# A graph network on one core: register loads of the scalar engine spread over the steps, layer 3's sums a group later, layer 2's one-hot columns read from memory

## Chip, cores and metric

The kernel runs on one core of a Trainium2 chip. The metric is device time in microseconds (us), the median of repeated runs. TensorE multiplies, VectorE and ScalarE work on tiles of 128 partitions, GpSimd issues the gathers, and SyncE issues the other transfers.

## What is computed

Four layers of a graph network on 6250 nodes of 256 features and 100,000 edges, sorted by their destination. Each layer adds its result to x:

```
h = relu(layernorm(x))
layer 0:  x += sum over 4 heads of softmax(leaky(...)) * (h W)[dst], first 6250 edges
layer 1:  x += segment_sum((h W)[src] * norm[edge], dst)
layer 2:  attention over edges, 8 heads of 32, then a feed-forward block
    scores = sum(q[dst] * (k[src] + (edge_attr We + be))) * scale * edge_weight
    ex = exp(scores - segment_max(scores, dst)[dst])
    out = segment_sum(ex / segment_sum(ex, dst)[dst] * v[src], dst)
layer 3:  graph attention, 8 heads
    alpha = leaky_relu(a_src[src] + a_dst[dst] + a_edge, 0.2)
    ea = exp(alpha - segment_max(alpha, dst)[dst]); weights = ea / den[dst]
    x = layernorm(x + segment_sum(xp[src] * weights, dst) + bias)
```

## The kernel before

All nodes' rows lie on the chip, 49 tiles of 128 nodes in `xr` ([128, 49 x 256]). The edges are walked in 832 **steps**. A step is 128 edges in a row and one tile of 128 destination nodes, so a block of edges that spans two tiles takes two steps. The kernel is a row of stages with a barrier between them: the tables of the walk, layer 0, then for layers 1, 2 and 3 a projection (TensorE, all nodes, table rows written to memory) and an edge loop. `layer1_edges` is the loop of layer 1, `attention_edges` that of layers 2 (`scored` is true) and 3.

In an edge loop GpSimd gathers, for each step, 128 rows of the table by source node (`got`, a ring of 32 steps in the attention loops, 8 in layer 1). VectorE compares the edges' destinations with a row of numbers, which gives a one-hot matrix `sel` (edges x nodes of the tile). TensorE multiplies `sel` with the rows and adds the product to one of four PSUM banks, one for each destination tile in work. ScalarE, at every step, copies the bank of the last tile out to `acc` and clears the bank after next. Which bank, and where in `acc`, differs from step to step with the data, so these engines load the numbers into registers (`offsets`): four steps at a time, ScalarE twelve registers at once, for the rows LAST, SLOT and CLEAR of `k.steps`.

Each engine's program is written out by hand in **ticks**: `body(it, u)` is tick u of a round of 32, and an operation on step t stands at tick t plus its lag. `quad(it, u, lag)` is work on four steps at once, `group(it, u, tick, back)` work on a group of G = 16 steps. Engines meet only at semaphores, and each runs its own ticks in order, so a wait holds back all that stands behind it. The attention loops go as follows, for the step or quad beginning at t, group b being steps 16b to 16b+15:

- tick t: SyncE loads the transposed one-hot `selt` (stored by layer 1); t+3: in layer 2 ScalarE widens it to fp32 in `tr` (L1348)
- t+5, t+6: TensorE fetches the destination's part per edge, `pq` (layer 2: q rows, L1302; layer 3: `a_dst`, three bf16 parts added up in PSUM, L1307)
- t+7 to t+10: in layer 2 VectorE adds the edge's part to the key (L1237), multiplies by pq twice (L1250) and sums (L1255)
- 16b+22 to 16b+33: the running maxima of group b, a chain of small operations of VectorE, TensorE and ScalarE (`maxima`). In layer 3 it begins with the logits (L1101). Its last result `fac` is the factor by which the open bank has to be rescaled
- 16b+32: ScalarE's exponential `ex` (L1358)
- t+34: VectorE builds `sel` (L1221) and the weighted rows `wgt` (L1224) of four steps, in rings of 16; this frees four slots of `got`, for which GpSimd waits
- 16b+38: VectorE rescales the open bank (L1213), after all sums of the group before
- t+38: TensorE's sum of step t (L1281); in layer 3 two matmuls of zeros ahead of each (L1279, `FILL`), on unused columns of the bank
- t+39: ScalarE's copy out (L1369) and clear (L1334)

`U, LAG, LATE = 2 * G, 40, 6` sets the last three lags. Layer 2's rings are cut out of `xr`, whose rows are stored before its projections and loaded back after the loop (`rows_kept`); layer 3's rings lie in a tile of their own, `le_room`.

## Time and profile before

| | us |
|---|---|
| median of 3 runs (5541.88 to 5553.52) | 5547.8 |
| profiled execution | 5557.9 |
| its span, first to last instruction | 5556.1 |
| layer 1's edge loop, 577 to 1665 | 1088 |
| layer 2's edge loop, 1908 to 3530 | 1622 |
| layer 3's edge loop, 4144 to 5410 | 1266 |

The profile is of one execution; times in it are from the start of its span. "Busy" is the time in which an engine executes instructions that are counted, without register loads and waits. POOL is GpSimd, DVE VectorE, ACT ScalarE, PE TensorE (PEld its weight loads) and SPq SyncE's queue. The clock is the one granted to TensorE, as a share of 2.4 GHz.

### The profile page before, as it was taken

How to read it: one execution, taken by the hardware profiler on the slowest of the kernel's cores; microseconds unless marked ns; L12 is line 12 of the kernel's file. 1: busy time of each engine (PE TensorE's matmuls, PEld its weight loads, DVE VectorE, ACT ScalarE, POOL GpSimd, SP SyncE). 2: the span in 40 equal slices, each digit the busy share in tenths (PEclk: the TensorE clock that was granted, in tenths of full speed). 3: DMA queues.
4: the chain of work that ended last, by engine and by line, in shares of the span. 5: the costliest groups of instructions: out<-in, count | busy, mean ns of one | idle time of the engine just before them, and what ended most of it. 6: DMA issues, size and time to landing. Idle time of an engine off the chain costs nothing. (4 is left out here: it accounts for less than half of the span.)

```text
span 5556.1 us, 101114 instructions
## 1 busy us (share of the span) xinstructions
PE 3654.7 (66%) x18328; PEld 2616.0 (47%) x18329; DVE 3300.9 (59%) x7103; ACT 2283.5 (41%) x6607; POOL 2913.2 (52%) x2871
## 2 busy tenths in 40 slices
PE   1033677777773877666666667489977777777770
PEld 0022455554552744444444444279964555555540
DVE  6434455555556588888888788362225555555559
ACT  2123445545542134444444444433334444444443
POOL 2143677777760265555555555140017666666646
PEclk9976899999886878888888898699988988888895
DMA  4321556566552465565555556200024444444431
GB/s 128 86 70 59 146 167 170 166 168 169 166 162 77 128 178 163 171 168 163 169 168 168 160 167 169 84 1 0 0 78 127 119 118 117 117 119 120 118 80 46
DMA packets 488061, 687.82 MB, mean 124 GB/s; under 512 B 196723, under 2 KB 361937, under 8 KB 487597
## 3 DMA queue, kind: packets, MB, share of 16 engines
q0 software_dynamic: 154832, 464.50, 30.5%
q1 hardware_dynamic: 333020, 221.40, 13.4%
q14 instruction: 183, 1.49, 0.1%
q8 instruction: 26, 0.43, 0.0%
HBM read 591.76 MB, written 95.43 MB: 124 GB/s over the span
## 5 line engine op out<-in xcount | busy, mean ns | idle before, releaser
L1068 POOL DMA_INDIRECT e_got<-t_kv,srct x832 | 905.6, 1088 | 674.5 <-DVE xr L1224 480.4
L1068 POOL DMA_INDIRECT e_got<-t_xp,srct x832 | 857.2, 1030 | 368.0 <-issue 239.3
L1369 ACT ACTIVATE acc<-e_sum x1664 | 646.5, 389 | 981.6 <-PE e_sum L1281 681.4
L669 POOL DMA_INDIRECT l_got<-t,srct x832 | 823.7, 990 | 253.6 <-PE l_sum L750 133.8
L750 PE MATMUL l_sum<-l_got,l_sel 128*128 128x256 f32 x1664 | 627.7, 467 | 290.6 <-DMA l_got<-t,srct 258.6
L1281 PE MATMUL e_sum<-xr 128*128 128x264 f32 x1664 | 597.4, 467 | 151.1 <-ACT e_sum L1334 110.6
L1334 ACT ACTIVATE e_sum<-e_zeros 128x264 f32 (+1 forms) x1672 | 653.6, 391 | 24.6 <-POOL e_zeros L1064 21.8
L1281 PE MATMUL e_sum<-le_room 128*128 128x264 f32 x1664 | 589.3, 440 | 0.0
L1302 PE MATMUL e_pq<-acc,xr 128*128 x1664 | 534.7, 453 | 72.9 <-DVE xr L1250 62.4
L799 ACT ACTIVATE acc<-l_sum x832 | 318.1, 382 | 539.1 <-PE l_sum L750 508.7
L1279 PE MATMUL e_sum<-e_idle 128*128 128x248 bf16 x1664 | 353.6, 299 | 244.4 <-ACT e_sum L1334 121.4
L750 PEld LDWEIGHTS l_sum<-l_got,l_sel 128*128 128x128 f32 x1664 | 284.0, 213 | 452.0 <-issue 447.9
L1281 PEld LDWEIGHTS e_sum<-xr 128*128 128x128 f32 x1664 | 319.1, 216 | 297.3 <-issue 255.1
L1302 PEld LDWEIGHTS e_pq<-acc,xr 128*128 128x128 f32 x1664 | 361.8, 229 | 204.5 <-issue 141.9
L719 DVE CAST l_turned<-l_pr 128x512 bf16<-128x512 f32 x208 | 143.8, 691 | 333.3 <-PE l_pr L768 308.5
L1063 POOL MEMSET e_idle<- 128x512 bf16 x2 | 1.0, 524 | 637.3 <-POOLq L1758 430.5
L784 ACT ACTIVATE l_sum<-l_zeros 128x256 f32 (+1 forms) x836 | 320.0, 383 | 11.5 <-POOL l_zeros L665 11.4
L1250 DVE TENSOR_TENSOR xr<-xr,e_pq 128x512 f32<-128x512 f32 x416 | 278.7, 676 | 66.8 <-PE e_pq L1302 56.6
L1237 DVE TENSOR_TENSOR xr<-e_got,xr 128x1024 f32<-128x1024 f32 x208 | 253.5, 1219 | 105.0 <-DMA e_got<-t_kv,srct 104.9
L1281 PEld LDWEIGHTS e_sum<-le_room 128*128 128x128 f32 x1664 | 292.7, 220 | 17.3 <-issue 0.3
L1279 PEld LDWEIGHTS e_sum<-e_idle 128*128 128x128 bf16 x1664 | 120.9, 103 | 365.1 <-issue 314.5
L596 PE MATMUL p_pj_t<-ident,p_pj_z 128*128 128x128 f32 x392 | 82.5, 296 | 305.4 <-ACT p_pj_z L569 303.6
(288 smaller groups left out, 6726.2 us busy)
## 6 DMA issues: line engine op xcount, KB each, us to landing
e_selt<-one_hot_rows SPq DMA_DIRECT2D x416, 128.0 KB, 2.9
l_ef<-in_edge_attr_dram SPq DMA_DIRECT2D x832, 32.0 KB
one_hot_rows<-l_turned SPq DMA_DIRECT2D x208, 128.0 KB
l_got<-t,srct POOLq DMA_INDIRECT x832
layer_edge_part<-l_ep SPq DMA_DIRECT2D x52, 256.0 KB
xr<-layer_edge_part SPq DMA_DIRECT2D x52, 256.0 KB, 3.8
e_got<-t_kv,srct POOLq DMA_INDIRECT x832
e_got<-t_xp,srct POOLq DMA_INDIRECT x832
```

The costliest lines, as they stand in the source:

```text
L669: pool.indirect_dma_start(got[:, t % R, :], None, table, bass.IndirectOffsetOnAxis(k.src[:, t:t + 1], 0)).then_inc(s_got[t % R], 16)
L750: nc.tensor.matmul(banks[:, ds(at[0][u % 4], D)], sel[:, u % 8, :], got[:, u % R, :], start=False, stop=True, skip_group_check=True).then_ ...
L784: clear = lambda at: nc.scalar.activation(banks[:, at], zeros[:, :], ACT.Copy).then_inc(s_clear, 1)
L799: nc.scalar.activation(k.acc[:, ds(at[1][u % 4], D)], banks[:, ds(at[0][u % 4], D)], ACT.Copy).then_inc(s_acc, 1)
L1068: pool.indirect_dma_start(got[:, t % U, :], None, table, bass.IndirectOffsetOnAxis(k.src[:, t:t + 1], 0)).then_inc(s_got[t % U // 4], 16)
L1237: nc.vector.tensor_tensor(prod[:, slot % 8:slot % 8 + 4, :].rearrange("p s (h c) -> p s h c", h=H), got[:, slot:slot + 4, 0:D].rearrange(" ...
L1250: nc.vector.tensor_tensor(two, two, pq[:, m * 512:m * 512 + 2 * D], ALU.mult).then_inc(s_mul, 1)
L1279: nc.tensor.matmul(banks[:, ds(own_bank[0][a % 4] + AW, 512 - AW)], idle[:, 0:P], idle[:, 0:512 - AW], start=False, stop=True, skip_group_ ...
L1281: nc.tensor.matmul(banks[:, ds(own_bank[0][a % 4], AW)], sel[:, a % 16, :], wgt[:, a % 16, :], start=False, stop=True, skip_group_check=Tr ...
L1302: last = nc.tensor.matmul(pq[:, 2 * n * D // 2:2 * n * D // 2 + D], one_hot, k.acc[:, ds(tile + AW, D)], start=True, stop=True)
L1334: clear = lambda at: nc.scalar.activation(banks[:, at], zeros[:, :], ACT.Copy).then_inc(s_clear, 1)
L1369: nc.scalar.activation(k.acc[:, ds(at[1][r % 4], AW)], banks[:, ds(at[0][r % 4], AW)], ACT.Copy).then_inc(s_acc, 1)
```

## The change

Three edits of the edge loops, and what they need:

1. ScalarE loads its registers in three batches of four at three different ticks of each four, and the ones for the clear after the copy has been issued (`Evictions`), in all three loops. `k.steps` gets four more columns for it. (`IN_PE` is 4, as before.)
2. Layer 3: LATE becomes 24 and the rings 32 steps, so a step's sum comes at t+56 and the rescaling at 16b+56; `fac` is doubled. The filler matmuls go. The three parts of `a_dst` lie side by side, one matmul of 24 columns in place of three of 8, and VectorE adds them up ("parts"). The rings now lie in `xr`, which is stored ahead of the projection and loaded with the parameters of the next stage.
3. Layer 2: LATE becomes 8 (sum at t+40, rescaling at 16b+40). Layer 1 also stores the one-hot columns as bf16 (`selb`, 208 stores of 128 KB); layer 2 loads them at tick t+24 and ScalarE widens them to `sel` at t+33, in place of VectorE's comparison.

```diff
+class Evictions:
+    def __init__(self, k, u0):
+        self.k, self.u0, self.at = k, u0, {}
+    def __call__(self, nc, s, r, row, begin):
+        back = (r - begin) % 4
+        if back == 0 or self.u0(r) or row not in self.at:
+            back = min(back, s) if isinstance(s, int) else back
+            top = (NT - 1) * AW if row == SLOT else (BANKS - 1) * 512
+            self.at[row] = r - back, offsets(nc, self.k.steps[row:row + 1, ds(s - back, 4)], mybir.EngineType.Activation, top)
+        first, values = self.at[row]
+        return values[r - first]
...
 def layer1_edges(nc, k, table, we, be_row, ef):      # SyncE, VectorE
+                        sp.dma_start(k.selb_dram.ap()[:, ds(f * (4 * P), 4 * P)],
+                                     selb[:, n, :, :].rearrange("p s c -> p (s c)")).then_inc(s_put[n], 16)
...
                         wait(dve, s_row, f - 1)
+                        wait(dve, s_put[u // 4 % 2], (it * (U // 8) + u // 8) * 32)
...
 def attention_edges(nc, tag, k, table, first, a_dst, room):
-    U, LAG, LATE = 2 * G, 40, 6
+    U = 2 * G
+    LATE, RING = (8, 16) if scored else (24, 32)
+    LAG = -(-(U + LATE + 1) // 4) * 4
...
+                    if scored and (q := quad(it, u, U - 8)):                     # SyncE
+                        f, slot, t = q
+                        n = slot // 4 % 4
+                        wait(sp, s_sel, f - 3)
+                        sp.dma_start(selb[:, n, :], k.selb_dram.ap()[:, ds(f * (4 * P), 4 * P)]).then_inc(s_selb[n], 16)
...
-                            nc.vector.tensor_tensor(per_step(lg[:, par, :]), last_cols(par),
-                                                    per_step(pq[:, par * 512:par * 512 + FW]), ALU.add).then_inc(s_stat, 1)
+                            nc.vector.tensor_reduce(
+                                per_step(lg[:, par, :]),
+                                pq[:, par * 512:par * 512 + 3 * FW].rearrange("p (s m h) -> p s h m", m=3, h=H), AX.X,
+                                ALU.add).then_inc(s_stat, 1)
+                            own(b, "parts")
+                            nc.vector.tensor_tensor(per_step(lg[:, par, :]), per_step(lg[:, par, :]), last_cols(par),
+                                                    ALU.add).then_inc(s_stat, 1)
...
-                    if g := group(it, u, LATE, 2):
+                    if g := group(it, u, LATE % G, 2 + LATE // G):
...
-                        wait(dve, s_mm, t - 12)
+                        wait(dve, s_mm, t + 4 - RING)
+                        if not scored:
                             nc.vector.tensor_tensor(sel[...], iota, drel, ALU.is_equal)
...
+                        if a % 4 == 0 and scored:                                # TensorE
+                            pe.wait_ge(s_sel, it * QB + a // 4 + 1)
                         pe.wait_ge(s_wgt, it * QB + a // 4 + 1)
-                        for n in range(FILL if not scored else 0):
-                            nc.tensor.matmul(banks[:, ds(own_bank[0][a % 4] + AW, 512 - AW)], idle[:, 0:P],
-                                             idle[:, 0:512 - AW], start=False, stop=True, skip_group_check=True)
...
-                                    for part_ in range(3):
-                                        last = nc.tensor.matmul(pq[:, o:o + H], one_hot, ...)
+                                    last = nc.tensor.matmul(pq[:, o:o + 3 * H], one_hot, a_dst[:, ds(tile * (3 * H), 3 * H)],
+                                                            start=True, stop=True)
...
+                    if scored and (q := quad(it, u, U + 1)):                     # ScalarE
+                        act.wait_ge(s_selb[n], 16 * (it * 2 + (u - U - 1) // G + 1))
+                        wait(act, s_mm, t + 4 - RING)
+                        nc.scalar.activation(sel[...], selb[:, n, :], ACT.Copy).then_inc(s_sel, 1)
...
-                        if r % 4 == 0 or u == 0:
-                            for n, row in enumerate((LAST, SLOT, CLEAR)):
-                                at[n] = offsets(nc, k.steps[row:row + 1, ds(s - r % 4, 4)], ...)
+                        last, slot = at(nc, s, r, LAST, 0), at(nc, s, r, SLOT, 1)
                         wait(act, s_mm, s)
                         wait(act, s_acc, s)
+                        nc.scalar.activation(k.acc[:, ds(slot, AW)], banks[:, ds(last, AW)], ACT.Copy).then_inc(s_acc, 1)
+                        clean = at(nc, s, r, CLEAR, 2)
                         act.wait_ge(s_clear, s + BANKS)
+                        clear(ds(clean, AW))
...
 def gnn_kernel(...):                                 # layer 3
+                        sp.dma_start(k.x_dram.ap(), xrv).then_inc(s_keep3, 16)
                 row_stats(nc, "p16", k, None)
...
-            with nc.sbuf_tensor("le_room", [P, ROOM], F32) as room:
-                attention_edges(nc, "e3", k, t_xp, 0, a_parts, room[:, :])
+            attention_edges(nc, "e3", k, t_xp, 0, a_parts, xrv)
...
-            load(nc, "ld5", [(b3[:, :], spread(bias3)), (g3[:, :], spread(gamma3)), (be3[:, :], spread(beta3))])
+            load(nc, "ld5", [(xrv, k.x_dram.ap()), (b3[:, :], spread(bias3)), (g3[:, :], spread(gamma3)), (be3[:, :], spread(beta3))])
```

## Rows read from the trace of the kernel before

**Rows 1.** Stretches of the three edge loops; busy time of each engine.

```profile
core 0: us, PE busy (x) PEld busy (x) DVE busy (x) ACT busy (x) POOL busy (x), PEclk, DMA share, GB/s
577.00:1665.00 1088.00, 803.13 (x3744) 560.02 (x3744) 560.62 (x1253) 541.70 (x1669) 823.97 (x833) 0.90 0.60 166
1908.00:3530.00 1622.00, 1114.19 (x3744) 736.99 (x3744) 1331.82 (x2289) 686.72 (x1982) 906.39 (x834) 0.85 0.58 165
4144.00:5410.00 1266.00, 941.62 (x6240) 639.57 (x6240) 658.52 (x1613) 571.27 (x1774) 858.02 (x834) 0.88 0.43 116
```

**Rows 2.** Grouped lines, layer 1: busy us, mean ns | idle before, released by.

```profile
L669 POOL DMA_INDIRECT l_got<-t,srct x832 | 823.7, 990 | 253.6 <-PE l_sum L750 133.8 <-issue 119.8
```

**Rows 3.** Grouped lines of layer 2's loop.

```profile
L1068 POOL DMA_INDIRECT e_got<-t_kv,srct x832 | 905.6, 1088 | 674.5 <-DVE xr L1224 480.4 <-issue 194.1
...
L1221 DVE TENSOR_TENSOR xr<-iota,drel 128x512 f32<-128x512 f32 x208 | 141.2, 679 | 56.0 <-ACT e_ex L1358 56.0
...
L1348 ACT ACTIVATE xr<-e_selt 128x512 f32<-128x512 bf16 x208 | 129.6, 623 | 29.3 <-PE e_pq L1302 26.3 <-DMA e_selt<-one_hot_rows 2.9
```

**Rows 4.** Waits in layer 2's loop: us in total, times, longest.

```profile
DVE xr L1237 <- DMA e_got<-t_kv,srct: 104.9, 81, 9.4
...
DVE xr L1221 <- ACT e_ex L1358: 56.0, 24, 3.1
```

**Rows 5.** Grouped lines of layer 3's loop.

```profile
L1068 POOL DMA_INDIRECT e_got<-t_xp,srct x832 | 857.2, 1030 | 368.0 <-issue 239.3 <-DVE le_room L1224 128.8
...
L1279 PE MATMUL e_sum<-e_idle 128*128 128x248 bf16 x1664 | 353.6, 299 | 244.4 <-ACT e_sum L1334 121.4 <-issue 80.8 <-DVE e_sum L1213 38.3
...
L1307 PE MATMUL e_pq<-a_parts,e_selt 128*128 x2496 | 188.9, 172 | 10.4 <-DMA e_selt<-one_hot_rows 8.7 <-issue 1.4
...
L1325 PE MATMUL e_pb<-ident,e_mx 128*128 128x128 f32 x52 | 17.0, 327 | 0.9 <-DVE e_mx L1177 0.8
```

**Rows 6.** Waits in layer 3's loop.

```profile
DVE e_sum L1213 <- PE e_sum L1281: 171.9, 21, 8.3
...
DVE e_sum L1213 <- ACT e_sum L1334: 146.5, 30, 7.8
...
PE e_sum L1279 <- ACT e_sum L1334: 120.7, 121, 1.8
```

**Rows 7.** Transfers: count, KB each, median us from issue to landing.

```profile
e_selt<-one_hot_rows SPq DMA_DIRECT2D x416, 128.0 KB, 2.9
...
rows_kept<-xr SPq DMA_DIRECT2D x1, 6272.0 KB, 18.3
...
xr<-rows_kept SPq DMA_DIRECT2D x1, 6272.0 KB, 17.8
```

**Rows 8.** VectorE in order of time, layer 2: start, us [idle before].

```profile
2704.92 1.25 DVE L1224 TENSOR_TENSOR xr<-e_got,e_ex 128x1056 f32<-128x1056 f32 x1
...
2715.94 1.29 DVE L1237 TENSOR_TENSOR xr<-e_got,xr 128x1024 f32<-128x1024 f32 x1 [1.49 <-DMA e_got<-t_kv,srct]
...
2719.41 1.24 DVE L1224 TENSOR_TENSOR xr<-e_got,e_ex 128x1056 f32<-128x1056 f32 x1
```

**Rows 9.** TensorE in order of time, layer 3, a stretch at half clock.

```profile
4705.46 1.09 PE L1281 MATMUL e_sum<-le_room 128*128 128x264 f32 x2
4706.35 0.62 PE L1279 MATMUL e_sum<-e_idle 128*128 128x248 bf16 x2
4706.76 1.09 PE L1281 MATMUL e_sum<-le_room 128*128 128x264 f32 x2
```

**Rows 10.** ScalarE in order of time, drain of layer 3.

```profile
5403.39 0.39 ACT L1369 ACTIVATE acc<-e_sum  x1 [0.98 <-PE e_sum L1281]
...
5406.94 0.39 ACT L1369 ACTIVATE acc<-e_sum  x1 [0.98 <-PE e_sum L1281]
```

**Rows 11.** In order of time, between the stages ahead of layer 3's loop.

```profile
4054.01 0.49 DVE L1937 COPY w3t<-w3p 128x256 f32<-128x256 f32 x2 [0.55 <-PEq L1782]
...
4065.26 12.02 SPq L620 DMA_DIRECT2D t_xp<-p_pj_b  x8
```

**Rows 12.** VectorE in order of time, after layer 3's loop.

```profile
5415.87 0.52 DVE L1775 TENSOR_SCALAR rd<-acc 128x392 f32<-128x392 f32 x1 [14.94 <-PEq L1397]
```

More of the change, by code:

```diff
@@ L35 @@
 OWN, CLEAR, LAST, SLOT = 0, 32, 64, 96
+IN_PE = 4
 CH = P // H
@@ L365, in _ @@
                 bank = lambda row: nc.vector.tensor_scalar(row, row, BANKS - 1, 9, ALU.bitwise_and, ALU.logical_shift_left)
-                own, clear, last, slot = (k.steps[n:n + 1, :] for n in (OWN, CLEAR, LAST, SLOT))
+                v(nc.vector.memset(k.steps[:, NS:NS + 4], 0))
+                own, clear, last, slot = (k.steps[n:n + 1, 0:NS] for n in (OWN, CLEAR, LAST, SLOT))
                 v(nc.vector.tensor_scalar(own, all_j[OWN:OWN + 1, :], 0.0, None, ALU.add))
@@ L445, in globals_of @@
     k.src = sb("srct", [P, NS], I32)
-    k.steps = sb("steps", [P, NS], I32)
+    k.steps = sb("steps", [P, NS + 4], I32)
     walk = sb("walk", [P, NS], I32)
@@ L788, in _ @@
                 act.wait_ge(s_clear, BANKS)
-                at = [None, None, None]
+                at = Evictions(k, lambda r: r == 0)
                 def body(it, u):
                     s = it * U + u
-                    if u % 4 == 0:
-                        for n, row in enumerate((LAST, SLOT, CLEAR)):
-                            at[n] = offsets(nc, k.steps[row:row + 1, ds(s, 4)], mybir.EngineType.Activation,
-                                            (NT - 1) * AW if row == SLOT else (BANKS - 1) * 512)
+                    last, slot = at(nc, s, u, LAST, 0), at(nc, s, u, SLOT, 1)
                     wait(act, s_mm, s)
                     wait(act, s_acc, s)
-                    nc.scalar.activation(k.acc[:, ds(at[1][u % 4], D)], banks[:, ds(at[0][u % 4], D)], ACT.Copy
-                                         ).then_inc(s_acc, 1)
+                    nc.scalar.activation(k.acc[:, ds(slot, D)], banks[:, ds(last, D)], ACT.Copy).then_inc(s_acc, 1)
+                    clean = at(nc, s, u, CLEAR, 2)
                     act.wait_ge(s_clear, s + BANKS)
-                    clear(ds(at[2][u % 4], D))
+                    clear(ds(clean, D))
                 ticks(act, NS, U, 0, body)
@@ L1005, in attention_edges @@
         s_selt = [sem(f"sselt{n}") for n in range(4)]
+        s_selb, s_sel = [sem(f"sselb{n}") for n in range(4)] if scored else None, sem("ssel")
         s_key, s_mul, s_dot = sem("skey"), sem("smul"), sem("sdot")
@@ L1062, in _ @@
             def _(pool):
-                nc.gpsimd.memset(idle[:, :], 0.0).then_inc(s_zero, 1)
                 nc.gpsimd.memset(zeros[:, :], 0.0).then_inc(s_zero, 1)
@@ L1939, in _ @@
                         dve.wait_ge(s_w, KT)
+                with nc.Block() as block:
+                    @block.sync
+                    def _(sp):
+                        sp.dma_start(k.x_dram.ap(), xrv).then_inc(s_keep3, 16)
                 row_stats(nc, "p16", k, None)
```

101 lines of the change are left out of this document (50 added, 51 removed).

## The prediction

> **What bounds the kernel now.** I read the stretches first, because the kernel is a row of stages and the change touches three of them: the edge loops of layers 1, 2 and 3, 3976 of 5556.1 us [rows 1]. Each makes 832 steps, in groups of 16 (52 groups). Two engines are candidates in each: GpSimd, which issues one gather a step, and VectorE.
>
> In layer 1 the grouped lines settle it. GpSimd's gathers take 823.7 us and the idle time before them 253.6 us, together 1077.3 of the stage's 1088 [rows 1, 2]. 253.6/832 is 0.305 us, the gap between any two gathers, also where nothing is waited for ("issue"). So GpSimd never really waits; the stage is 832 x 1.295 us and nothing else in it can shorten it.
>
> In layer 2 the gathers have 905.6 us of work and 674.5 us of idle time, of which 480.4 wait for VectorE's weighting L1224 to free slots of the ring of 32 [rows 3]. Gather to gather that is 1580.1/52 = 30.4 us a group. VectorE is busy 1331.8 us, 25.6 a group [rows 1], so it sets the pace, but not alone: the waits show 104.9 us for gathers that have not landed and 56.0 for ScalarE's exponential [rows 4].
>
> In layer 3 nobody is full. Gathers: 857.2 + 368.0 = 1225.2 us, 23.6 a group, of which 128.8 wait for VectorE's L1224 [rows 5]. VectorE is busy only half of the stage. The waits say why it is late: 171.9 + 146.5 = 318.4 us stand ahead of L1213, the rescaling of a bank, for TensorE's sums and ScalarE's clears [rows 6]. TensorE is busy 941.6 of 1266 us [rows 1], 353.6 of them in the filler matmuls of L1279 [rows 5].
>
> **The change, part by part.**
>
> *Layer 1.* The one-hot columns are stored too (208 more stores of 128 KB) and VectorE waits for a store before it reuses the tile. VectorE is idle 527 of 1088 us, 2.5 us for each four steps [rows 1]; a transfer of that size lands in 2.9 us [rows 7], and it has a round of four steps, 5.2 us, to land. Hidden. SyncE issues it ahead of nothing that is urgent: its next loads feed a step four later. ScalarE's loads are off the path, since GpSimd alone is on it. I take 0. Below nothing is excluded (the 1.295 us a step is untouched). Above: the stage's traffic grows from 166 to some 191 GB/s. If gathers' issue stretched from layer 1's 990 ns to layer 2's 1088 ns it would cost 832 x 0.098 = 82 us; nearest is layer 1's own row, whose DMA share (0.60) is already above layer 2's (0.58), so I keep 20 us as the upper end.
>
> *Layer 2, VectorE.* The comparison L1221 leaves it: 208 x 0.679 = 141.2 us [rows 3], 2.7 us a group. Where VectorE's own work sets the pace all of it is gained. Where it waits for a gather it is less. One turn of that loop: weighting starts at 2704.92, frees four slots, and the key addition that needs them starts at 2715.94, having waited 1.49 us; the second next weighting starts at 2719.41 [rows 8]. Only 3.47 us of those 14.5 are VectorE's own tail, with one L1221 in it. Of eight steps that are bound so, 0.68 us is gained and not 1.36. The wait occurred 81 times in 208 [rows 4], that is, about three quarters of the eight-step turns had one; all turns bound gives -70 us, none gives -141. I take 2.0 us a group, **-104 us**. ScalarE's loads are spread, so the 12 that stand ahead of the exponential at each loop edge shrink to four; of the 56.0 us I add nothing and keep 20 for the lower end.
>
> *Layer 2, the other engines.* ScalarE gets 208 widening copies like L1348's, 623 ns each [rows 3], 130 us, on 687 of 1622 us: with register loads (1.2 us in four steps, below) some 20 us of a group of 28. They are issued seven steps ahead of the sum that needs them. SyncE issues 208 more loads nine steps ahead, behind nothing but the copies. If this cover were gone the whole -104 would be. Two more steps of lag and copies in the drain: +3.
>
> *Layer 3, steady part.* The sum of a step comes 22 steps after its weighting instead of 4, with rings of 32; the fillers go (353.6 us of TensorE); 12 small matmuls of four steps become 4 (188.9 us, of which about a third stays [rows 5]); VectorE gains a reduce of 384 elements, at the rate of L1221 (512 in 692 ns) about 0.5 us a group. The rescaling still waits for the sum just before it. But VectorE now stands there at tick 8 of a group, after two weightings (1.25 us each), two comparisons (0.69) and the logits, about 6 us, instead of at tick 6 after one of each, while TensorE has lost the fillers: a step in the slow stretch took 1.30 us, of which the filler starts 0.41 ahead of the sum, so 0.89 is left [rows 9]. Eight such steps and two quarters of small matmuls are 7 to 8 us against VectorE's 6, so of 6.1 us a group (318.4/52) I expect 1 to 2 left. VectorE's group is then 1266/52 = 24.3 - 4.6 + 0.5 = 20.2 us, below GpSimd's 16 x (1.030 + 0.305) = 21.4. GpSimd becomes the bound: 832 x 1.335 = 1111 us for 1225.2, at most -115. Loop edges leave something: **-100 us**. Below -115 there is nothing, unless gathers themselves get faster; above, the worst is the last rival.
>
> *Layer 3, drain.* After the last gather there were 39 steps of lag and there are 57. In the drain ScalarE sets the pace: four steps from 5403.39 to 5406.94, 3.55 us, of which eight instructions 0.6 us apart in pairs are 2.4 and twelve register loads 1.2 [rows 10]. 18 x 0.89 = 16 us if all is in a row; some of the old drain was waiting for VectorE, which the longer one covers: **+10** (0 to 16).
> The Trainium skill, DMA: Bandwidth & Descriptors, section Latency and other measured facts, gives a load into a register a floor of about 600 ns that four loads together share. By it three batches of four in place of one of twelve would cost 1.8 us and not the 1.2 of the row; the trace has only the batch of twelve, and no row shows it split. By that rule the drains of layers 2 and 3, about 24 rounds of four, would be 24 x 0.6 = 14 us longer and the time 5396; that is in neither the sum nor the bounds.
>
> *Layer 3, saving the rows.* The rings lie in xr, so it is stored before the projection and loaded again after. The load takes 17.8 us [rows 7] and nothing hides it: today VectorE starts L1775 at 5415.87, 5.9 us after the stage's end [rows 1, 12]; with it it starts about 20 after: **+15** (12 to 18). The store takes 18.3 us and is issued near 4054.5, so it ends near 4073, while the projection's first table store is issued at 4065.26 and one follows every 1.5 us (8 in 12.02) [rows 7, 11]. If they queue behind the big store, four output tiles absorb some 6 of those 7.7 us, and landing adds 1 to 2; bounds 0 to 8, **+4**, and **+1** for two more empty blocks (0.55 us in one such gap [rows 11]).
>
> **The sum** against the profiled execution's own 5557.9 us (span 5556.1): 0 - 104 + 3 - 100 + 10 + 15 + 4 + 1 = -171, so 5387. That execution was 10 us above the median of the runs, 5547.8; a median of runs would be 5377. I give **5382**, between them.
>
> **Rivals.**
> *Gathers bind layer 2.* VectorE's saved time turns into waiting for gathers, as 19 GB/s of column loads join 165. For: the 81 waits. Against: VectorE itself is busy 25.6 of 30.4 us a group, so most turns are its own work. At -35 to -70 us the time is 5416 to 5451, say 5435.
> *Layer 3 stays coupled.* The rescaling still waits one sum behind, so 3 to 5 of the 6.1 us remain and GpSimd keeps waiting; it gains 0 to -45: 5440 to 5480, say 5460. For: nothing in the order of the two engines at that point has changed. Against: TensorE has lost over a third of its work.
> *More than the sum.* Layer 2 gives its whole 141 and the loop edges 20, layer 3 its 115: 5310 to 5330.
> *Slower: TensorE at half clock.* The fillers keep TensorE busy. Without them its granted clock, 0.88 of full in this stage [rows 1], could stay at 1.2 GHz, and TensorE set the pace: 16 x 0.89 = 14.2 us of sums, small matmuls a third of 188.9/52 us doubled, 2.4, eight maxima matmuls like L1325 (327 ns [rows 5]) up to 4, and its idle time of today, (1266 - 941.6)/52 = 6.2: 26.8 us a group against 24.3, +130 where I have -100. That is 5382 + 230 = 5612. It decides from 24.3 + (104 - 3 - 30)/52 = 25.7 us a group on. Against: 120.7/52 = 2.3 of the 6.2 are waits for clears [rows 6], which shrink as ScalarE's load bursts do, and layer 2, with no filler, was granted 0.85.
> The Trainium skill, TensorE: Matmul & The Clock Gate, section HAM oscillation, says that a matmul engine that idles between bursts is throttled again each time. By that rule this rival is what happens; layer 2's 0.85 without fillers speaks for a mixture.
> That the change does nothing would need both loops to keep their pace; I see no mechanism for both.
>
> **How the numbers follow.** Forecast 0.50 (own range 5345 to 5420), gathers bind 0.17, layer 3 coupled 0.16, more 0.10, half clock 0.05, and 0.02 for both losses at once, near no change. Range 5300 to 5490: it reaches to both partial cases and to the larger gain, with the 20 us of layer 1 inside. A measurement of this kernel can tell about 0.2%, 11 us. Faster 0.92, the same 0.02, slower 0.06.
>
> **What the changed kernel's profile would show.** Layer 1: gathers 1077 us as before; if their mean rises, traffic was not free. Layer 2: no comparison on VectorE, its busy time near 1190 us, the stage near 1520; the wait for gathers grows, and if the stage stays above 1555 it took the gain. Layer 3: waits ahead of the rescaling below 100 us, GpSimd's wait for L1224 below 30, stage near 1176, granted clock between 0.6 and 0.85; if the clock is at half and sums are 1.3 us apart, the last rival holds. A reload of 18 us ahead of denominators. What would make me wrong is a wait that I took for slack: ScalarE late with the widened columns, or SyncE held back by them.

## The result: faster by 0.7%, a quarter of what was predicted

The changed kernel took 5506.36 us (median of 4 runs, 5503.94 to 5510.29), the kernel before, beside it on the same chip, 5545.77: ratio 0.9928, 95% interval 0.9911 to 0.9945. Predicted were 5382 us with a range that ended at 5490, so the direction held and the size didn't: 39 us of a forecast 164. The profiled execution's span is 5505.3 us where it was 5556.1.

The three edge loops of the changed kernel, busy time of each engine, as in [rows 1]:

```profile
569.00:1687.00 1118.00, 793.13 (x3744) 582.73 (x3744) 564.50 (x1250) 547.33 (x1669) 819.90 (x833) 0.85 0.66 186
1931.00:3490.00 1559.00, 1091.74 (x3736) 757.89 (x3736) 1204.72 (x2081) 791.03 (x2179) 909.44 (x833) 0.84 0.64 189
4113.00:5340.00 1227.00, 834.86 (x2904) 494.98 (x2904) 685.66 (x1665) 579.25 (x1764) 888.04 (x833) 0.73 0.43 120
```

VectorE lost 127 us of work in layer 2, as it should, but the stage lost only 63 and, at 1559 us, stayed above the 1555 that the prediction named as the sign of a lost gain; layer 1 became 30 us longer. The grouped lines that answer to [rows 2, 3, 5] (busy us, mean ns | idle before, released by):

```profile
L1089 POOL DMA_INDIRECT e_got<-t_kv,srct x832 | 909.1, 1093 | 605.0 <-DVE xr L1251 404.7 <-issue 200.3
L1089 POOL DMA_INDIRECT e_got<-t_xp,srct x832 | 887.7, 1067 | 279.9 <-issue 243.3 <-DVE xr L1251 36.6
L684 POOL DMA_INDIRECT l_got<-t,srct x832 | 819.6, 985 | 285.9 <-issue 160.4 <-PE l_sum L769 125.5
...
L1372 ACT ACTIVATE xr<-e_selb 128x512 f32<-128x512 bf16 x208 | 128.9, 619 | 1.5
```

In layer 1 the gathers' own time is the old one (985 ns, 990 before), but the idle time before them, the fixed 253.6 us until now [rows 2], is 285.9: GpSimd really waits, for the first time (its longest wait for TensorE's sum is 2.2 us, where it was 0.3). In layer 3 its wait for VectorE went from 128.8 us [rows 5] to 36.6, and each gather grew from 1030 to 1067 ns.

The waits of layer 1's loop in the changed kernel (us in total, times, longest), against which the kernel before had 17.5 us on the first of these lines:

```profile
PE l_sum L769 <- ACT l_sum L803: 303.6, 327, 2.8
...
ACT l_sum L803 <- issue: 243.9, 234, 1.7
...
POOL l_got L684 <- PE l_sum L769: 125.5, 306, 2.2
```

TensorE waits for ScalarE's clear, and the clear for nothing that the profile shows ("issue"): what stands there in ScalarE's program are its register loads. Layer 2's waits, which answer to [rows 4], and layer 3's, which answer to [rows 6]:

```profile
DVE xr L1264 <- DMA e_got<-t_kv,srct: 113.1, 69, 10.3
DVE xr L1277 <- PE e_pq L1328: 102.5, 61, 2.8
DVE xr L1251 <- ACT xr L1390: 67.5, 32, 3.3
```

```profile
PE e_sum L1307 <- ACT e_sum L1358: 308.3, 270, 3.0
...
ACT e_sum L1358 <- issue: 223.0, 233, 1.0
...
DVE e_sum L1239 <- ACT e_sum L1358: 163.6, 51, 13.3
DVE e_fac L1227 <- PE e_px L1353: 154.4, 52, 3.2
```

In layer 2 VectorE's wait for gathers hardly grew (104.9 to 113.1 us), but its waits for the q rows that TensorE fetches (102.5, 56.6 before) and for the exponential (67.5, 56.0 before) did. In layer 3 the rescaling waits no longer for TensorE (171.9 us in [rows 6]), but still 163.6 for a clear, and the factor `fac` waits 154.4 for its product where it waited 88.8.

Where the span went, from the first to the last gather of each loop and between them (us; the row of differences sums to -50.8):

```
                    up to L1  layer 1   gap  layer 2   gap  layer 3   tail    span
before                 578.7   1076.0 254.3   1578.1 658.0   1224.2  186.8  5556.1
after                  570.7   1104.1 258.0   1512.7 668.9   1165.8  225.1  5505.3
difference              -8.0    +28.1  +3.7    -65.4 +10.9    -58.4  +38.3   -50.8
predicted                  0        0     0     -104    +8     -100    +25    -171
```

(The first column holds no edit's work and varied from 566 to 579 us over all kernels below.)

### The profile page after: what moved, and what is told of

It is laid out like the page before. It is cut to its first block and busy times, and to the rows that moved or that the text cites. A ratio compares the mean times of both kernels' runs of the same rounds, so it can differ in the third digit from the quotient of the medians.

```text
span 5505.3 us, 93723 instructions
## 1 busy us (share of the span) xinstructions
PE 3523.0 (64%) x15000; PEld 2518.9 (46%) x15001; DVE 3206.5 (58%) x6948; ACT 2409.9 (44%) x6815; POOL 2942.1 (53%) x2869
## 5 line engine op out<-in xcount | busy, mean ns | idle before, releaser
L1307 PE MATMUL e_sum<-xr 128*128 128x264 f32 x3328 | 1332.9, 515 | 636.9 <-ACT e_sum L1358 495.2
L1307 PEld LDWEIGHTS e_sum<-xr 128*128 128x128 f32 x3328 | 677.0, 235 | 925.0 <-issue 852.3
L1089 POOL DMA_INDIRECT e_got<-t_xp,srct x832 | 887.7, 1067 | 279.9 <-issue 243.3
L684 POOL DMA_INDIRECT l_got<-t,srct x832 | 819.6, 985 | 285.9 <-issue 160.4
L769 PE MATMUL l_sum<-l_got,l_sel 128*128 128x256 f32 x1664 | 643.8, 481 | 331.3 <-ACT l_sum L803 303.6
L769 PEld LDWEIGHTS l_sum<-l_got,l_sel 128*128 128x128 f32 x1664 | 309.5, 229 | 451.5 <-issue 445.2
L1358 ACT ACTIVATE e_sum<-e_zeros 128x264 f32 (+1 forms) x836 | 326.2, 390 | 231.0 <-issue 223.9
L1358 ACT ACTIVATE e_sum<-xr 128x264 f32 (+1 forms) x836 | 326.7, 391 | 144.7 <-issue 129.9
L1277 DVE TENSOR_TENSOR xr<-xr,e_pq 128x512 f32<-128x512 f32 x416 | 279.8, 676 | 105.9 <-PE e_pq L1328 102.5
L1264 DVE TENSOR_TENSOR xr<-e_got,xr 128x1024 f32<-128x1024 f32 x208 | 253.4, 1218 | 114.2 <-DMA e_got<-t_kv,srct 113.1
L1251 DVE TENSOR_TENSOR xr<-e_got,xr 128x1056 f32<-128x1056 f32 x208 | 259.2, 1247 | 67.7 <-ACT xr L1390 67.5
L1251 DVE TENSOR_TENSOR xr<-e_got,e_ex 128x1056 f32<-128x1056 f32 x208 | 260.3, 1252 | 0.0
L1282 DVE TENSOR_REDUCE xr<-xr 128x32 f32<-128x1024 f32 x208 | 251.2, 1208 | 0.2
```

Source lines behind the costliest of these rows:

```text
L684: pool.indirect_dma_start(got[:, t % R, :], None, table, bass.IndirectOffsetOnAxis(k.src[:, t:t + 1], 0)).then_inc(s_got[t % R], 16)
L769: nc.tensor.matmul(banks[:, ds(at[0][u % IN_PE], D)], sel[:, u % 8, :], got[:, u % R, :], start=False, stop=True, skip_group_check=True).t ...
L1089: pool.indirect_dma_start(got[:, t % U, :], None, table, bass.IndirectOffsetOnAxis(k.src[:, t:t + 1], 0)).then_inc(s_got[t % U // 4], 16)
L1251: nc.vector.tensor_tensor(wgt[:, slot % RING:slot % RING + 4, :].rearrange("p s (h c) -> p s h c", h=H), got[:, slot:slot + 4, first:].rea ...
L1264: nc.vector.tensor_tensor(prod[:, slot % 8:slot % 8 + 4, :].rearrange("p s (h c) -> p s h c", h=H), got[:, slot:slot + 4, 0:D].rearrange(" ...
L1277: nc.vector.tensor_tensor(two, two, pq[:, m * 512:m * 512 + 2 * D], ALU.mult).then_inc(s_mul, 1)
```

## The experiments

Each ratio is to runs of the kernel before on the same chip (their medians 5541 to 5554 us), with its 95% interval. The kernels ran on different chips, so ratios compare best; 0.001 of a ratio is 5.5 us. Times of a layer are of one execution each, and kernels whose code for a layer is the same differ in it by 5 us in layer 1 (1082.6 to 1087.2), 18 in layer 2 (1453.2 to 1471.1) and 9 in layer 3 (1168.3 to 1177.1), so smaller differences show nothing by themselves. First the edits one against another, then layer 3's.

**burst_all.** ScalarE's twelve loads back in one batch ahead of the copy, in all three loops; the rest as changed.

```diff
-        back = (r - begin) % 4
+        back = r % 4
...
-    last, slot = at(nc, s, r, LAST, 0), at(nc, s, r, SLOT, 1)     # the clear's loads behind the copy
+    last, slot, clean = (at(nc, s, r, row, 0) for row in (LAST, SLOT, CLEAR))
```

> The changed kernel with ScalarE's twelve register loads in one batch every four steps again, ahead of the copy, in all three loops; all else as changed. Theory (a batch costs about the same for 4 or for 12 loads, so three batches hold ScalarE back by 0.6 to 0.8 us more in four steps, and TensorE waits for its clears): layer 1's gathers go back from 1105 to about 1077 us, TensorE's wait for clears in layer 1 from 304 to under 40 us, layer 3's drain gets 8 us shorter; the whole 5506 becomes 5430 to 5465. Rival (the added traffic of the columns slows the gathers of layers 1 and 2): layer 1 stays at 1105, the whole within 10 us of 5506.

Measured 5434.52 us, ratio 0.9788 (0.9775 to 0.9802): 72 us faster than the changed kernel. Layer 1 1083.5 us, layer 2 1471.1, layer 3 1177.1, tail 215.5; TensorE's wait for clears in layer 1 is 42.0 us. The theory holds, with layer 1 some 6 us above what it said. The batch itself shows in layer 3's drain, where ScalarE sets the pace. First the changed kernel, then this one (start, us, [idle before]):

```profile
5316.39 0.38 ACT L1398 ACTIVATE acc<-e_sum  x1
5317.58 0.39 ACT L1358 ACTIVATE e_sum<-e_zeros 128x264 f32 x1 [0.81 <-issue]
...
5318.79 0.39 ACT L1398 ACTIVATE acc<-e_sum  x1 [0.22 <-issue]
...
5320.03 0.39 ACT L1398 ACTIVATE acc<-e_sum  x1 [0.56 <-PE e_sum L1307]
...
5320.63 0.38 ACT L1398 ACTIVATE acc<-e_sum  x1
```

```profile
5259.40 0.39 ACT L1399 ACTIVATE acc<-e_sum  x1 [1.07 <-PE e_sum L1307]
...
5262.91 0.39 ACT L1399 ACTIVATE acc<-e_sum  x1 [1.06 <-issue]
```

Four steps take 4.24 us spread (5316.39 to 5320.63) and 3.51 in one batch, close to the 3.55 before the change [rows 10]; over ten rounds of layer 3's drain the mean is 4.34 against 3.66, as TensorE delays some of them. The idle time between instructions is 1.6 us with three batches of four loads and 1.07 with one of twelve; the 0.56 ends with TensorE's sum, which had itself waited for a clear. Three small holes don't cost less than one large one, and one of them now stands between a copy and its clear, for which TensorE waits. How much is due to the number of batches and how much to that place is not shown: no kernel splits the loads and keeps those of the clear ahead of the copy.

**before_split.** The kernel before with `Evictions` (the spread loads) and nothing else.

> The kernel before with the split register loads alone. Theory: slower than 5546 by 28 us from layer 1, some 3 in the drains, and 0 to 40 in layers 2 and 3 where ScalarE's clears are waited for already: 5575 to 5620. Rival (split loads are harmless, traffic is the cause): within 10 us of 5546.

Measured 5660.61 us, ratio 1.0194 (1.018 to 1.0208). Alone, this edit makes the kernel 2% slower: layer 1 +18.2 us, layer 2 +73.8, layer 3 +0.9, and +12.5 in the two drains. The cause stands, but the theory's upper end (5620) was passed by 40 us: layer 2 suffers most, where VectorE's wait for the q rows grows from 56.6 to 117.8 us and that ahead of the rescaling from 33.4 (for sums) to 88.0 (for clears). TensorE's wait for the clear in layer 1 is 311.5 us here too.

**burst_l1_only.** One batch in layer 1 alone.

> The changed kernel with the loads in one batch in layer 1 alone. Theory: layer 1 at 1077 us, all behind it as changed: 5506 - 28 = 5478. Rival: 5506.

Measured 5501.12 us, ratio 0.9907 (0.9892 to 0.9922). Layer 1 falls from 1104.1 to 1086.2 us, not to 1077, and GpSimd's idle time is the fixed 253.6 again. What is left above 1076 is the gathers' own length (1003 ns in the mean, 990 before). The whole falls by 5 us only, by 12 if ratios are compared, so the theory's 5478 was missed: of the 18 us of layer 1, 7 are lost in the profiled execution ahead of layer 1, where the two kernels are alike, and 7 in layers 2 and 3.

**no_columns.** The changed kernel, but layer 1 stores no one-hot columns and VectorE compares in layer 2; the loads stay spread.

```diff
-    sp.dma_start(k.selb_dram...), sp.dma_start(selb..., k.selb_dram...)      # 208 stores, 208 loads
-    nc.scalar.activation(sel[...], selb[:, n, :], ACT.Copy)                  # widening
+    nc.vector.tensor_tensor(sel[...], iota, drel, ALU.is_equal)
```

> The changed kernel without the one-hot columns through memory: layer 1 doesn't store them, layer 2 compares on VectorE. Split loads stay. Theory: layer 1 stays at 1105 us of gathers, since the split loads are its cause; layer 2 loses what the columns gave, 1514 becomes 1570 to 1600: the whole 5560 to 5590. Rival (traffic): layer 1 goes back to 1077, layer 2 to about 1560: the whole 5520 to 5540.

Measured 5485.33 us, ratio 0.9883 (0.9868 to 0.9898): the changed kernel is faster without its most costly edit. Both expectations missed by far (5560 to 5590 and 5520 to 5540). Layer 1 is 1090.5 us, midway between the theory's 1105 and the rival's 1077. Layer 2 is 1496.8 us, 16 less than with the columns, though VectorE has 141 us more to do. Its waits (VectorE's, layer 2's loop):

```profile
DVE xr L1261 <- DMA e_got<-t_kv,srct: 85.6, 61, 9.6
DVE xr L1274 <- PE e_pq L1323: 52.9, 49, 1.9
...
DVE xr L1245 <- ACT xr L1385: 7.6, 22, 0.4
```

The widening copies had taken from ScalarE time that the exponential and the row copies (for which TensorE's q rows wait) need: those two waits are 60 us against the changed kernel's 170. This left a question: with neither columns nor better loads, what had brought layer 2 from 1578 to 1497?

**before_late8.** The kernel before, with layer 2's sum eight steps behind its group instead of six.

```diff
-    U, LAG, LATE = 2 * G, 40, 6
+    LAG, LATE = (44, 8) if scored else (40, 6)
```

> The kernel before with one thing of the change: in layer 2 the summing stands eight steps behind its group (LATE 8, LAG 44) where it stood six; layer 3 keeps six. Comparisons, loads and rings are those of before. Theory (the two steps give layer 2's gain: with LATE 6 the batch of twelve loads, the eviction and the rescaled group fall into the same step as ScalarE's copy of the one-hot rows and wait on a factor only just made, and with 8 they fall between): layer 2 falls from 1578 us, first to last gather start, to 1440 to 1490, layers 1 and 3 stay at 1076 and 1224, total 5440 to 5470. Rival (layer 2's gain is the comparison that VectorE lost, as the prediction had it): layer 2 within 15 us of 1578, total 5540 to 5565.

Measured 5465.32 us, ratio 0.9855 (0.984 to 0.987). This one number beats the changed kernel. Layer 2 fell to 1491.2 us, 87 of them from two steps of lag. VectorE's wait for the exponential, 56.0 us [rows 4], is gone, that ahead of the rescaling fell from 33.4 to 4.7, and that for the q rows from 56.6 to 25.8; a new one of 35.8 for the chain of maxima is smaller than these together. The kernel before and this one:

```profile
DVE xr L1250 <- PE e_pq L1302: 56.6, 47, 1.9
...
DVE e_sum L1213 <- PE e_sum L1281: 33.4, 39, 3.6
```

```profile
DVE xr L1238 <- DMA e_got<-t_kv,srct: 117.5, 60, 9.5
DVE e_heads L1146 <- PE e_px L1317: 35.8, 38, 1.9
DVE xr L1251 <- PE e_pq L1303: 25.8, 24, 1.8
```

VectorE's waits fall by 67 us in all, the stage by 87; where the other 20 went was not followed up.

**burst_late6.** burst_all with `LATE` 6 in layer 2.

> The changed kernel with ScalarE's twelve loads in one batch, and layer 2's summing six steps behind its group again instead of eight; the one-hot columns still come through memory and VectorE still doesn't compare in layer 2. Theory (the two steps give the gain): layer 2 rises from 1471 us to 1560 to 1640, total 5525 to 5600. Rival (VectorE's relief gives it): layer 2 within 20 us of 1471, total 5425 to 5455.

Measured 5471.83 us, ratio 0.9857 (0.984 to 0.9874). Layer 2 rose by 46 us to 1517.2, not by 90 or more: both expectations missed. (Its profiled execution is 7 us above its median.) With LATE 6 layer 2's other edits, the columns above all, are worth 61 us (1578.1 to 1517.2), with LATE 8 some 20 (1491.2 to 1471.1), so they and the two steps don't add up: both mostly spare VectorE waits, of which there are fewer left.

**burst_no_columns.** burst_all without the columns.

> The changed kernel with ScalarE's twelve loads in one batch and with the one-hot columns made by VectorE's comparison in layer 2 again, none stored in layer 1, none widened by ScalarE. Theory (the columns cost more than they give): layer 1 falls from 1083.5 to 1076 to 1080 us, as its transfers are halved, layer 2 from 1471 to 1450 to 1465, total 5405 to 5425. Rival (with the loads in one batch ScalarE has room for the widening, and VectorE's comparisons bind again): layer 2 at 1485 or more, total 5440 or more.

Measured 5430.19 us, ratio 0.9791 (0.9778 to 0.9805), where burst_all had 0.9788: no difference. Both expectations missed, as the time lies between them. Layer 2 is 1480.9 us (+10, within what layer 2 varies by), layer 1 1071.8 (-12): what the columns give one stage, if anything, they take from the other. Layer 2's waits say why 141 us less work on VectorE buys so little. In burst_all, and then without the columns:

```profile
DVE xr L1277 <- PE e_pq L1328: 83.9, 66, 1.9
DVE xr L1251 <- ACT xr L1390: 38.9, 22, 2.5
```

```profile
DVE xr L1274 <- PE e_pq L1323: 12.4, 12, 1.8
```

The widening copies on ScalarE cost VectorE some 110 us of waits, also with the loads in one batch.

**burst_l3_ring16.** burst_all with layer 3 like layer 2: eight steps late, rings of 16, in place of 24 and 32.

```diff
-    LATE, RING = (8, 16) if scored else (24, 32)
+    LATE, RING = (8, 16)
```

> The changed kernel with ScalarE's twelve loads in one batch, and layer 3 sums eight steps behind its group in rings of 16, as layer 2 does, and not 24 in rings of 32; its other edits (three partial products in one matmul, no fillers, room in the resident rows) stay. Theory (the group later is what lets layer 3 go at the gathers' pace): layer 3 rises from 1177 to 1215 to 1230 us, total 5470 to 5490, with the wait of the rescaling for TensorE and ScalarE above 100 us again; its drain is some 15 us shorter. Rival (two steps more do in layer 3 what they do in layer 2, the sixteen others nothing): layer 3 within 10 us of 1177, total 5415 to 5440.

Measured 5386.86 us, ratio 0.9718 (0.9705 to 0.9731). The theory fell, and the rival was too timid: layer 3 is 1144.7 us, 32 *less* than a group later, and the tail 16 less. With the loads in one batch a group of extra lag, with the rings to hold it, was no help at all.

**before_late8_both.** The kernel before, `U, LAG, LATE = 2 * G, 44, 8` and nothing else.

> The kernel before with the summing eight steps behind its group in layers 2 and 3, where it stood six; nothing else of the change (fillers, three partial products, rings of 16, 12 loads a batch all as before). Theory (layer 3's gain too is where in the sixteen steps the rescaling and the batch of loads stand, two steps being enough): layer 3 falls from 1224 to 1140 to 1180 us, its waits ahead of the rescaling from 318 to under 120 us in all, total 5375 to 5420. Rival (layer 3 needs the fused product or the loss of the fillers beside it): layer 3 within 15 us of 1224, total 5450 to 5475.

Measured 5384.73 us, ratio 0.9711 (0.9698 to 0.9724). Two numbers in one line, with fillers, three partial products and comparisons all in place, give 162 us, as much as any kernel here that computes the whole result, and all that the theory said came in. Layer 2 is 1493.6 us, layer 3 1151.5. What happens at the rescaling, first in the kernel before, then in this one (VectorE, start, us, [idle before]):

```profile
4699.78 1.25 DVE L1224 TENSOR_TENSOR le_room<-e_got,e_ex 128x1056 f32<-128x1056 f32 x1
4709.11 0.44 DVE L1213 TENSOR_TENSOR e_sum<-e_sum,e_fac 128x264 f32 x1 [8.08 <-PE e_sum L1281]
4709.46 0.68 DVE L1221 TENSOR_TENSOR le_room<-iota,drel 128x512 f32<-128x512 f32 x1
```

```profile
4599.31 1.25 DVE L1224 TENSOR_TENSOR le_room<-e_got,e_ex 128x1056 f32<-128x1056 f32 x1
4605.89 0.38 DVE L1101 TENSOR_TENSOR e_lg<-e_got,e_pq 128x128 f32<-128x128 f32 x1 [5.33 <-DMA e_got<-t_xp,srct]
...
4607.88 0.44 DVE L1213 TENSOR_TENSOR e_sum<-e_sum,e_fac 128x264 f32 x1 [0.48 <-DVE e_lg L1124]
```

With LATE 6 the rescaling is the first thing in tick 6: VectorE stands 8.08 us before it, and the next weighting, which frees gather slots, stands behind. With LATE 8 VectorE has done tick 6 (comparison, weighting, logits) before it comes to the rescaling at tick 8, by which time the sum is there; it waits for gathers instead, that is, for GpSimd, which now never waits for it. Gathers and the waits of VectorE in layer 3:

```profile
L1068 POOL DMA_INDIRECT e_got<-t_xp,srct x832 | 899.4, 1081 | 253.3 <-issue 253.3
```

```profile
DVE e_lg L1101 <- DMA e_got<-t_xp,srct: 249.1, 47, 22.5
...
DVE e_sum L1213 <- PE e_sum L1281: 16.6, 19, 1.0
```

**ring16_fill.** burst_l3_ring16 with the two filler matmuls a step back in layer 3.

> The fastest kernel so far (the changed one with the loads in one batch and layer 3 eight steps late in rings of 16) with layer 3's two filler matmuls a step put back. Theory (the clock they buy is worth nothing where GpSimd sets the pace): granted clock of layer 3 up from 0.7 to above 0.85, layer 3 within 8 us of 1145, total 5380 to 5395, the drain some 2 us shorter. Rival one (TensorE at the lower clock was holding layer 3 back in part): layer 3 at 1135 or less, total under 5378. Rival two (their own time lengthens each matmul and with it the chain from matmul to eviction to clear): layer 3 at 1160 or more.

Measured 5398.03 us, ratio 0.973 (0.9717 to 0.9744). The stretch of layer 3 without and with fillers, columns as in [rows 1]:

```profile
4037.00:5225.00 1188.00, 847.45 (x2912) 534.29 (x2912) 685.96 (x1664) 558.45 (x1773) 892.25 (x832) 0.70 0.46 125
```

```profile
4030.00:5245.00 1215.00, 834.52 (x4576) 546.44 (x4576) 686.82 (x1664) 557.70 (x1774) 916.01 (x834) 0.86 0.45 123
```

The granted clock rises from 0.70 to 0.86 and nothing is gained; the intervals of the two ratios overlap. The theory was right on the clock and missed layer 3 (1167.8 us, it said within 8 of 1145) and the whole (5380 to 5395) by 3 us; 1167.8 is what the second rival asked for (1160 or more), but not by the chain it named: GpSimd's idle time is the fixed 253.3, and the 23 us stand in longer gathers (916 us against 892). Why they are longer with fillers is not shown.

**ring16_no_columns.** burst_l3_ring16 without the columns.

> The fastest kernel so far without the one-hot columns through memory: VectorE compares in layer 2, layer 1 stores none. Theory (the columns are worth nothing once the sum stands eight steps late: they give layer 2 some 12 us and take as much from layer 1): total within 8 us of 5387. Rival (they still help or hurt by more): outside 5379 to 5395.

Measured 5396.73 us, ratio 0.9736 (0.9722 to 0.975), against 0.9718: a gain of 10 us for the columns, with intervals that overlap, and 2 us outside the theory's band. Layer 2 is 1483.3 us (+16).

**l3_late8_ring32.** Eight steps late, rings of 32.

> The changed kernel with the loads in one batch, layer 3 eight steps late, but in rings of 32 (wgt and one-hot tiles). Theory (lateness costs, the ring gives or takes nothing): as with rings of 16, layer 3 1140 to 1155 us, mean gather 1.06 to 1.09 us, total 5380 to 5395. Rival (the ring lets VectorE run ahead, and its multiplies then fall on the gathers more often, which is what made layer 3 32 us longer with the sums a group later): layer 3 1165 to 1180, mean gather 1.10 us or more, total 5405 to 5425.

Measured 5419.11 us, ratio 0.977 (0.9757 to 0.9784); its profiled execution was the fastest of five (5395.66; the others took 5416 to 5421), and had layer 3 at 1169.9 us with gathers of 1103 ns. The time lies between the two: of the 48 us from burst_l3_ring16 to burst_all, 10 to 15 go with the 16 more steps of lag (the tail is 200.0 us here, 215.5 in burst_all) and about 30 came with the larger ring, as the rival had it, through longer gathers, not through a wait. Why VectorE's work falls on them more often then stays open.

**after_l3_ring16.** The changed kernel, loads still spread, layer 3 eight steps late in rings of 16.

> The changed kernel with one edit: layer 3 sums eight steps behind its group in rings of 16 and not 24 in rings of 32; ScalarE's loads stay spread over the steps. Theory (eight steps are cushion enough, also for the spread loads): layer 3 at 1165 us or less, its tail some 15 us shorter than the 225 of the changed kernel, total 5455 to 5490. Rival (the spread loads need the group later: layer 3 is coupled to ScalarE again): layer 3 at 1190 us or more, total above 5510.

Measured 5493.08 us, ratio 0.9916 (0.99 to 0.9933), 3 us above the theory's end; layer 3 1171.5 us, tail 206.5. The rival fell: eight steps carry the spread loads too. But their price is not the same everywhere: between burst_l3_ring16 and this kernel layer 3 rises by 27 us (1144.7 to 1171.5), between burst_all and the changed kernel it falls by 11 (1177.1 to 1165.8), near what layer 3 varies by. The group later, with its larger rings, does cushion ScalarE's loads; it costs as much itself, and without the spread there is nothing to cushion. (The whole is the changed kernel's within the intervals, 0.9916 and 0.9928.)

**ring16_no_product.** burst_l3_ring16, with layer 3's weight product left out: VectorE writes ones to the tile.

> The kernel of burst_l3_ring16 with layer 3's weight multiply on VectorE (one a four steps, two operands from SBUF) replaced by a write of ones into the same tile, so the product of row and weight is left out and VectorE has less to do; all waits and counts stay. Theory (a gather that starts while VectorE multiplies waits for the end of the multiply, and this is all that lengthens layer 3's gathers): mean gather in layer 3 from 1073 ns to 945 to 965, layer 3 from 1145 us to 1040 to 1060, total near 5285. Rival (the gathers are lengthened by something else that runs with them, transfers or VectorE's other work): mean gather above 1020 ns, layer 3 above 1100.

Measured 5337.74 us, ratio 0.9634 (0.9615 to 0.9653); layer 3 1102.7 us. Its gathers:

```profile
L1089 POOL DMA_INDIRECT e_got<-t_xp,srct x832 | 850.4, 1022 | 253.6 <-issue 250.8 <-DVE xr L1252 2.7
```

The mean fell by 51 ns, half of what the theory said; the rival's numbers (mean above 1020, layer 3 above 1100) just came true, and with them its second candidate, VectorE's other work. The shortest gathers take 0.95 us; of the 65 us above that, 62 are on gathers that overlap VectorE's comparison, which also reads two operands from SBUF and had before stood in the product's shadow. So the theory named one of two culprits. GpSimd, then VectorE, in burst_l3_ring16 (start, us):

```profile
4600.04 2.03 POOL L1089 DMA_INDIRECT e_got<-t_xp,srct  x1 [0.30 <-issue]
4602.38 0.95 POOL L1089 DMA_INDIRECT e_got<-t_xp,srct  x1 [0.30 <-issue]
...
4604.88 1.22 POOL L1089 DMA_INDIRECT e_got<-t_xp,srct  x1 [0.30 <-issue]
4606.40 1.46 POOL L1089 DMA_INDIRECT e_got<-t_xp,srct  x1 [0.30 <-issue]
```

```profile
4600.00 1.25 DVE L1251 TENSOR_TENSOR xr<-e_got,e_ex 128x1056 f32<-128x1056 f32 x1
...
4604.59 0.69 DVE L1248 TENSOR_TENSOR xr<-iota,drel 128x512 f32<-128x512 f32 x1
4605.20 1.25 DVE L1251 TENSOR_TENSOR xr<-e_got,e_ex 128x1056 f32<-128x1056 f32 x1
4606.36 0.69 DVE L1248 TENSOR_TENSOR xr<-iota,drel 128x512 f32<-128x512 f32 x1
```

A gather that starts 0.04 us into the product takes 2.03 us, 0.95 and nearly all of the 1.25. One that starts 0.29 us into a comparison takes 1.22, and is not held by the product behind it; one that starts 0.04 us into the next comparison (4606.40) takes 1.46. The gather is held until the two-operand instruction that runs at its start is nearly over.

Layer 2 of the kernel before tells which instructions do it. VectorE's key addition L1237 reads two operands from SBUF, its sum L1255 is as long and reads one:

```profile
2707.41 1.20 DVE L1237 TENSOR_TENSOR xr<-e_got,xr 128x1024 f32<-128x1024 f32 x1
2707.69 1.75 POOL L1068 DMA_INDIRECT e_got<-t_kv,srct  x1 [0.30 <-issue]
...
2713.25 1.20 DVE L1255 TENSOR_REDUCE e_lg<-xr 128x32 f32<-128x1024 f32 x1
2713.47 0.94 POOL L1068 DMA_INDIRECT e_got<-t_kv,srct  x1 [1.53 <-DVE xr L1224]
```

Counted over the whole loop, the 199 gathers that start during L1237 take 0.56 us longer in the mean; the 205 that start during L1255, and the 89 that start during L1250, whose second operand lies in PSUM, take no longer than the shortest.

## Why the prediction was wrong

The span, taken apart by kernels that differ in one group of edits:

```
                                            layer 1  layer 2  layer 3    tail    span   ratio
before                                       1076.0   1578.1   1224.2   186.8  5556.1   1
+ eight steps late in both (before_late8_both) 1069.5 1493.6   1151.5   186.5  5388.0   0.9711
+ columns, one product for three, no fillers,
  rings in the rows (burst_l3_ring16)        1082.6   1466.9   1144.7   199.1  5380.7   0.9718
+ layer 3 a group later, rings of 32 (burst_all) 1083.5 1471.1 1177.1   215.5  5438.1   0.9788
+ ScalarE's loads spread (after)             1104.1   1512.7   1165.8   225.1  5505.3   0.9928
```

The forecast's 5382 is about what the first two lines of edits give (5387), but that is luck: layer 2's gain there comes mostly from the two steps of lag that the prediction priced as a small loss, and layer 3's from the same two steps, without a group more. The last two lines take 120 us of it back: 72 are ScalarE's spread loads, which the sum had at nothing in every loop, and 48 layer 3's further group of lag with its larger rings. By its own steps:

*Layer 1, 0: wrong, and the step that failed is "ScalarE's loads are off the path, since GpSimd alone is on it".* Measured +28.1, outside the +20 I kept. 21 of it are the spread loads (burst_all), 7 to 14 what the columns add in layer 1, through gathers of 999 ns (985 in burst_no_columns). GpSimd alone set the pace, but its slots come free behind TensorE's sum, which comes behind ScalarE's clear: the slack of that chain was never measured. The 1.2 us of loads were kept as a constant when cut in three; the drains show 1.6 us of idle time for three batches and 1.07 for one, and a round of four steps that is 0.7 us longer.
The Trainium skill, DMA: Bandwidth & Descriptors, section Latency and other measured facts, gives a load into a register a floor of about 600 ns, from which 1.8 us for three batches of four is an estimate. The sum is near the 1.6 us measured; the single gaps, 0.81, 0.22 and 0.56 us, are not each as long as that floor. Weighed in the steady loops too, and not in the drains alone, it would have spoken for a loss there.

*Layer 2, -104: mis-sized (-65.4) and credited to the wrong edit.* Two steps of lag give -85 to -87 without touching the comparison; I had priced them at +3. All other edits of layer 2 but the spread loads give a further 20 to 27 at LATE 8; taking the comparison away gives 10 to 16 of it (burst_no_columns, ring16_no_columns), within what layer 2 varies by, since the widening costs VectorE some 110 us of waits. The spread loads take 42 back. VectorE's busy time of 1205 us came as forecast (1190); that three quarters of it would turn into time did not. The rival "gathers bind layer 2" is near in size, but the wait for gathers grew by 8 us only; it was ScalarE, late with the exponential and the row copies. The text named a late ScalarE last, as what would make it wrong, but for the widened columns themselves.

*Layer 3, steady, -100: mis-sized (-58.4).* The mechanism, VectorE coming to the rescaling with a tick's more work behind it, is what before_late8_both shows, and it is worth -73 by itself. Two terms failed. The bound 832 x 1.335 took the gather's 1030 ns as fixed; freed from their waits the gathers fell more often on VectorE's two-operand work, 1067 ns here (31 us) and 1112 in burst_all (68 us); a further 26 us are idle time of GpSimd above its fixed gaps, where the sum allowed 15 for both together. And the rescaling's wait was to fall below 100 us: it fell to 163.6, for clears that the spread loads delay. The rival "stays coupled" asks for a GpSimd that goes on waiting, and it does for 36.6 us only, above the 30 I named. The clock came as forecast (0.73, between 0.6 and 0.85) and not at half, as the last rival had it; a lower clock's price is nothing by ring16_fill, which tests it at LATE 8 with the loads in one batch. In the changed kernel, where TensorE waits for clears, it was not tested.

*Drains, store and reload, +33: mis-sized (+49 in the second gap and the tail).* The reload (17.6 us) left +12.6 in the tail, near the +15; the group later left +16.4 where I said +10; the spread loads left +10 in each of the two drains. The store, +4, doesn't show beyond the few us by which that gap varies: it is 658.8 us in burst_all and 662.7 in burst_l3_ring16, 658.0 before.

## What to carry over

Where an engine waits for a result of a pipelined loop, move that wait behind the work the engine can do anyway, by as few steps as that takes, and try the one number alone before anything is rebuilt around it: here LATE 8 gave 162 us, and a further group of lag in layer 3, with the larger rings it needs, lost 48. An instruction on an engine that "isn't the bound" is free only up to the slack of the chain that frees the bound engine's slots, so follow that chain first, and time register loads by the batch, not by the load. When a wait goes, ask what the engine that waited will now collide with.

## What the hardware showed beside this

- Twelve register loads in one batch idle ScalarE for 1.07 us; as three batches of four, 0.81, 0.22 and 0.56 us. A round of four steps takes 3.51 us with the one batch and 4.24 with three; whether the number of batches or their place does it is open.
- A gather's issue on GpSimd (0.95 us) that starts during a VectorE instruction with two operands in SBUF (product, comparison, key addition) is held until that is nearly over, up to 2.03 us; one that starts during an instruction as long with one operand in SBUF is not. It cost layer 3 between 71 us (before) and 139 (burst_all), nearly all on gathers that meet the product (71 of 71, 135 of 139). The Trainium skill, SBUF — State Buffer, section Who interferes with whom, has such an instruction contend with a GpSimd instruction that reads SBUF. The trace agrees, as the gathers read their indices from `srct` in SBUF. The same section infers that such an instruction doesn't stall descriptor generation. Here the gather's issue as a whole is held; no run separates the reading of indices from the rest of it.
- Where GpSimd waits for nothing, 0.30 us lie between two gathers: 253.6 us over 832 in layer 1 before, 253.3 in layer 3 of before_late8_both.
- TensorE's granted clock in layer 3 was 0.86 with fillers (ring16_fill) and 0.70 without (burst_l3_ring16), and the time didn't follow: 5398 and 5387 us.
